# First silu ahead of chunk 4's high part, transposed combine weights behind up product 5, and one subtraction of chunk 1 on GpSimd

## The chip, the cores and the metric

The kernel runs on all 8 cores of one Trainium2 chip. Two cores share a batch row: each computes everything for its 256 tokens up to the last attention and writes its own 128 tokens. The cores do not talk to each other. The metric is the device time of the slowest core, in microseconds.

## What is computed

Six blocks are added to a residual stream x of 4 x 256 x 256 float32. The two MoE blocks matter here.

```python
x = x + 0.5 * moe(layernorm(x))            # first stage of this text
x = x + rope_attention(layernorm(x))
x = x + 0.5 * moe(layernorm(x))            # the same MoE weights again, "second stage"
x = x + 0.5 * lora_moe(layernorm(x))
x = x + marked_attention(layernorm(x))
x = x + 0.5 * lora_moe(layernorm(x))

def moe(xt):                               # 256 tokens x 256, 16 experts of 176, shared part of 352
    scores = sigmoid(xt @ gate_w.T)        # best 2 of 4 groups, then the best 4 experts
    combine = weights of those 4, divided by their sum, else 0
    h1, h3 = xt @ W1[e].T, xt @ W3[e].T
    y = sum over e of (silu(h1) * h3 * combine[:, e]) @ W2[e].T
    z = (silu(xt @ Ws1.T) * (xt @ Ws3.T)) @ Ws2.T
    return y + z
```

## The kernel before

Every product of the MoE is made in bfloat16 from float32 data split in two: a high part (the rounded value) and a low part (what rounding left). A product is three matmuls: high by high, low by high, high by low. The MoE's hidden units (352 shared, padded to 384, and 16 x 176) are cut into CH = 25 chunks of 128, the first SC = 3 of them shared. The weights of a chunk are 128 x 768 float32: two up matrices (for h1 and h3) and one down matrix, 256 columns each.

**How the weights are split.** SyncE loads chunk after chunk into 10 staging slots; the load of chunk c + 10 waits until chunk c is fully split (`is_split`). ScalarE makes the high part of a chunk (`w_hi<-scratch`, L1376, one instruction of 768 columns), called `split` in the code. GpSimd then makes the low part (`w_lo<-scratch,w_hi`, L1362) in three subtractions of 256 columns, parts 1 and 2 for the up product, part 3 for the down product. Chunk 1 (`BY_VECTOR`) is an exception: VectorE casts it (L1393) and subtracts it (L1397), each in one instruction. This is done once, in the first stage; the second stage finds the split weights in SBUF.

**What happens to a chunk.** TensorE makes up product c, in the first stage in two parts: the high part of product c + 1 (8 matmuls, `up_high`), then the low part of product c (4 matmuls, `up_low`). ScalarE takes the silu of h1 (L469). VectorE multiplies with h3 (`gated`: L347 for the three shared chunks, L349 for the others); this also frees the PSUM buffer, of which there are SLOTS = 4, so that up product c waits for gate product c - 4 (semaphore `h_free`). For the routed chunks VectorE then multiplies with the transposed combine weights (`combined`, L354). ScalarE rounds the result to ghi (L478), VectorE makes glo, the rest (`gated_low`, L361), and TensorE makes the down product (L572, 6 matmuls, `down`), which waits for glo(c).

**The combine weights.** VectorE computes them in `routing` (L393 to L438) from the scores, and the gate products 0 to 4 and glo(0) to glo(2) are written by hand between its steps. At the chunk of `COMB_AT` (6 in the first stage, 8 in the second) TensorE transposes them (`combT`, L598) and VectorE can begin `combined(3)`.

**The order is written out by hand.** Each engine's program is one list; nothing is scheduled at run time. On TensorE the first stage's down products 0 to 2 follow up products 3 to 5, and from chunk 7 on down product c - 4 follows low up product c. On ScalarE the functions silu, ghi (`high`) and `split` alternate. `AHEAD` = 2 says how far silu and gate products run ahead of `combined`.

## Time and profile before

| | |
|---|---|
| median of 3 runs | 204.99 us (204.8 to 205.52) |
| profiled execution, its own time | 204.57 us |
| its span on the slowest core (6) | 202.8 us |
| spans of the 8 cores | 201.5 to 202.8 us |
| busy share of the span: TensorE | 90% |
| VectorE, ScalarE, GpSimd | 66%, 52%, 32% |

The profile is of one execution. The span runs from the first to the last instruction of a core; the time of the execution is longer by what lies around it. Shares are over the whole span: GpSimd works mainly in the first stage, up to 58.65 us. A matmul is listed with about 0.27 us, but they are pipelined and one is issued every 0.11 us, so the starts are what to read. "Idle before" is the time that an engine did nothing ahead of an instruction, with what ended it.

### The profile page before, as it was taken

How to read it: one execution, taken by the hardware profiler on the slowest of the kernel's cores; microseconds unless marked ns; L12 is line 12 of the kernel's file. 1: busy time of each engine (PE TensorE's matmuls, PEld its weight loads, DVE VectorE, ACT ScalarE, POOL GpSimd, SP SyncE). 2: the span in 40 equal slices, each digit the busy share in tenths (PEclk: the TensorE clock that was granted, in tenths of full speed). 3: DMA queues.
4: the chain of work that ended last, by engine and by line, in shares of the span. 5: the costliest groups of instructions: out<-in, count | busy, mean ns of one | idle time of the engine just before them, and what ended most of it. 6: DMA issues, size and time to landing. Idle time of an engine off the chain costs nothing.

```text
span 202.8 us, 4241 instructions; the slowest of 8 cores (201.5 to 202.8 us)
## 1 busy us (share of the span) xinstructions
PE 182.8 (90%) x1594; PEld 140.1 (69%) x1601; DVE 132.8 (66%) x374; ACT 104.6 (52%) x245; POOL 63.9 (32%) x97
## 2 busy tenths in 40 slices
PE   7887999999998988998989999999999988898772
PEld 2565878888875545776558888888887746357540
DVE  3659286756676679995357559464556578888652
ACT  2489297676445177995326235334244104569420
POOL 2489999999951023000010000000000104700010
PEclk9999999999999999998799999999999999999998
DMA  5999996798000000000000000000000000000000
GB/s 97 301 290 322 350 268 184 228 320 248 0 0 3 0 0 0 5 3 0 0 5 0 3 0 0 3 0 0 5 0 0 3 0 0 0 0 3 3 0 27
DMA packets 4772, 13.54 MB, mean 67 GB/s; under 512 B 656, under 2 KB 1296, under 8 KB 4624
## 3 DMA queue, kind: packets, MB, share of 16 engines
q1 hardware_dynamic: 4752, 13.27, 22.1%
q8 instruction: 13, 0.21, 0.4%
q14 instruction: 7, 0.06, 0.1%
HBM read 13.14 MB, written 0.13 MB: 65 GB/s over the span
## 4 chain that ended last, share of the span: by engine, by line
PE 61%; DVE 20%; ACT 9%; issue 4%; DMA 4%; SPq 1%; POOL 0%; ACTq 0%; DVEq 0%
PE pp L520 28%; PE pp L572 15%; DMA scratch<-in_wall 4%; ACT scratch L743 3%; PE pp L277 2%; ACT scratch L752 2%; DVE scratch L709 2%; PE pp L864 2%; PE pp L995 2%; DVE nmax L703 2%; DVE xn L252 1%; PE pp L809 1%; DVE stats L236 1%; PE pp L779 1%; PE pp L822 1%
## 5 line engine op out<-in xcount | busy, mean ns | idle before, releaser
L520 PE MATMUL pp<-xT_hi,w_hi 128*128 128x256 bf16 x200 | 49.9, 273 | 2.0 <-DVE g L347 0.7
L1362 POOL TENSOR_TENSOR w_lo<-scratch,w_hi 128x256 bf16<-128x256 f32 x72 | 50.2, 734 | 3.5 <-ACT w_hi L1376 3.5
L520 PE MATMUL pp<-xT_lo,w_hi 128*128 128x256 bf16 x200 | 49.5, 272 | 0.0
L520 PE MATMUL pp<-xT_hi,w_lo 128*128 128x256 bf16 x200 | 42.3, 273 | 0.4 <-POOL w_lo L1362 0.3
L270 POOL TENSOR_TENSOR lnt<-lnt 128x2 f32<-128x2 f32 (+1 forms) x6 | 4.1, 690 | 114.1 <-DVE lnt L242 114.1
L469 ACT ACTIVATE silu<-pp 128x256 f32<-128x256 f32 x50 | 18.8, 380 | 29.9 <-PE pp L520 29.9
L349 DVE TENSOR_TENSOR QKT<-silu,pp 128x256 f32<-128x256 f32 x44 | 18.5, 421 | 22.4 <-ACT silu L469 22.2
L572 PE MATMUL pp<-w_hi,ghi 128*128 128x256 bf16 x100 | 27.2, 272 | 2.1 <-DVE glo L361 2.1
L478 ACT ACTIVATE ghi<-g 128x256 bf16<-128x256 f32 x50 | 20.6, 413 | 12.9 <-DVE g L354 10.5
L572 PE MATMUL pp<-w_hi,glo 128*128 128x256 bf16 x100 | 27.2, 272 | 0.0
L572 PE MATMUL pp<-w_lo,ghi 128*128 128x256 bf16 x100 | 27.2, 272 | 0.0
L361 DVE TENSOR_TENSOR glo<-g,ghi 128x256 bf16<-128x256 f32 x50 | 24.6, 491 | 0.4
L354 DVE TENSOR_TENSOR g<-QKT,pp 128x256 f32<-128x256 f32 x44 | 18.3, 416 | 8.1 <-PE pp L598 8.1
L520 PEld LDWEIGHTS pp<-xT_hi,w_hi 128*128 128x128 bf16 x200 | 19.3, 98 | 6.0 <-ACT xT_hi L458 1.5
L1376 ACT ACTIVATE w_hi<-scratch 128x768 bf16<-128x768 f32 x24 | 20.1, 836 | 3.8 <-DMA scratch<-in_wall 3.7
L520 PEld LDWEIGHTS pp<-xT_hi,w_lo 128*128 128x128 bf16 x200 | 19.6, 98 | 3.1 <-POOL w_lo L1362 0.9
L520 PEld LDWEIGHTS pp<-xT_lo,w_hi 128*128 128x128 bf16 x200 | 19.5, 99 | 2.3
L743 ACT ACTIVATE scratch<-pp,nmax 128x256 f32<-128x256 f32 (+1 forms) x48 | 17.5, 493 | 3.0 <-DVE nmax L703 3.0
L277 PE MATMUL pp<-w_hi 128*128 128x512 bf16 x64 | 16.8, 379 | 0.5 <-issue 0.2
L703 DVE TENSOR_REDUCE nmax<-pp 128x4 f32<-128x1024 f32 (+1 forms) x12 | 12.4, 1041 | 2.8 <-PE pp L809 2.6
L822 PE MATMUL pp<-cf,scratch 128*128 128x128 f32 x80 | 12.0, 278 | 1.6 <-DVE scratch L709 1.5
L709 DVE TENSOR_TENSOR scratch<-pp,scratch 128x512 bf16<-128x512 f32 x20 | 13.0, 684 | 0.4 <-ACT scratch L752 0.2
(189 smaller groups left out, 285.9 us busy)
## 6 DMA issues: line engine op xcount, KB each, us to landing
scratch<-in_wall SPq DMA_DIRECT2D x25, 384.0 KB, 7.3
wm<-in_wmisc SPq DMA_DIRECT2D x1, 2312.0 KB, 13.1
cf<-in_const_f SPq DMA_DIRECT2D x1, 353.0 KB, 4.4
x<-in_x SPq DMA_DIRECT2D x2, 128.0 KB, 2.1
cb<-in_const_bf SPq DMA_DIRECT2D x1, 224.0 KB, 4.5
out<-x_own SPq DMA_DIRECT2D x1, 128.0 KB, 1.9
cf<-in_const_f SPq DMA_DIRECT2D x1, 72.0 KB, 3.5
gate<-in_gate SPq DMA_DIRECT2D x1, 16.0 KB, 4.2
```

The costliest lines, as they stand in the source:

```text
L277: nc.tensor.matmul(ps, src[:, 0:P], src[:, P:P + 512], start=True, stop=True)
L349: nc.vector.tensor_tensor(u_s[n % (2 * SLOTS)], silu_s[n % SLOTS], h3(n), ALU.mult).then_inc(S["h_free"], 1)
L354: nc.vector.tensor_tensor(g_s[n % SLOTS], u_s[n % (2 * SLOTS)], psC, ALU.mult).then_inc(S["g"], 1)
L361: nc.vector.tensor_tensor(glo_s[s], g_s[n % SLOTS], ghi_s[s], ALU.subtract).then_inc(S["glo"], 1)
L469: nc.scalar.activation(silu_s[n % SLOTS], h1(n), ACT.Silu).then_inc(S["silu"], 1)
L478: nc.scalar.activation(ghi_s[n % G_SLOTS], g_s[n % SLOTS], ACT.Copy).then_inc(S["ghi"], 1)
L520: return nc.tensor.matmul((h1(c), h3(c))[m], w[:, at], xs[:, k * SEQ:(k + 1) * SEQ], start=first, stop=last, skip_group_check=(c == 0 or S ...
L572: mm = nc.tensor.matmul(psY[q], tile(g[s], q, P), w[:, at], start=(S is moe[1] and c == n == 0), stop=(c == CH - 1 and n == 2), skip_group ...
L709: nc.vector.tensor_tensor(PT_lo[m % 4], psPT[m % 3], PT_hi[m % 4], ALU.subtract).then_inc(S["PT_lo"], 1)
L743: e = nc.scalar.activation(Pr[q][:, (2 * a + c) * nk:(2 * a + c + 1) * nk], psS[q][:, a * 512 + c * nk:a * 512 + (c + 1) * nk], ACT.Exp, b ...
L1362: nc.gpsimd.tensor_tensor(w_lo[:, at], tile(w_stage[c % STAGES], m), w_hi[:, at], ALU.subtract).then_inc(w_lo_done, 1)
L1376: nc.scalar.activation(w_hi[:, c * CW:(c + 1) * CW], w_stage[c % STAGES], ACT.Copy).then_inc(w_hi_done, 1)
```

## The change

There are five edits. On ScalarE silu 0 is issued ahead of the high part of chunk 4. On VectorE glo(1) moves up, directly behind gate product 2, and glo(2) ahead of gate product 4; this is in `routing`, which both stages use. On TensorE the transposes of the first stage move from behind up product 6 to behind up product 5, and ahead of down product 2. Of chunk 1, GpSimd now subtracts the down part, between chunk 0 and chunk 2, and VectorE only the two up parts. The semaphore `vector_split` now counts 1 at VectorE's cast and 2 at its subtraction; the high part of up product 1 waits for 1 (`up_high` itself is unchanged), so for the cast alone. The loop of the down products is also written in another way; the order of the instructions that comes out of it differs only in the place of the transposes.

```diff
-COMB_AT = 6, 8
+COMB_AT = 5, 8
...
         def is_split(eng, c, part=3):
             if c == BY_VECTOR:
-                eng.wait_ge(vector_split, 1)
+                eng.wait_ge(vector_split, 2)
+                if part == 3:
+                    eng.wait_ge(w_lo_done, 4)
             else:
-                eng.wait_ge(w_lo_done, 3 * (c - (c > BY_VECTOR)) + part)
+                eng.wait_ge(w_lo_done, 3 * (c - (c > BY_VECTOR)) + (c > BY_VECTOR) + part)
...
             gated(2)
+            gated_low(1)
             link(nc.vector.tensor_reduce(wsum_ps, te(wts), axis=AX, op=ALU.add))
...
-            gated_low(1)
+            gated_low(2)
             gated(4)
-            gated_low(2)
...
             nc.scalar.preload_act_table(ACT.Silu)
-            split(range(EARLY, EARLY + 1))
...
             silu(0)
+            split(range(EARLY, EARLY + 1))
...
-                if S is moe[0] and SC <= c < 2 * SC:
-                    down(c - SC)
                 if c == COMB_AT[moe.index(S)]:
...
-                if c >= lag and not (S is moe[0] and c - lag < SC):
+                if S is moe[0]:
+                    if SC <= c < 2 * SC:
+                        down(c - SC)
+                    elif 2 * SC <= c < CH - 1 and c - lag >= SC:
+                        down(c - lag)
+                elif c >= lag:
                     down(c - lag)
-            for c in range(CH - lag, CH):
+            for c in range(CH - lag - (S is moe[0]), CH):
                 down(c)
...
+            def low(c, m):
+                at = slice(c * CW + m * D, c * CW + (m + 1) * D)
+                nc.gpsimd.tensor_tensor(w_lo[:, at], tile(w_stage[c % STAGES], m), w_hi[:, at],
+                                        ALU.subtract).then_inc(w_lo_done, 1)
+
             for n, c in enumerate(c for c in range(CH) if c != BY_VECTOR):
                 pool.wait_ge(w_hi_done, n + 1)
                 for m in range(3):
-                    at = slice(c * CW + m * D, c * CW + (m + 1) * D)
-                    nc.gpsimd.tensor_tensor(w_lo[:, at], tile(w_stage[c % STAGES], m), w_hi[:, at],
-                                            ALU.subtract).then_inc(w_lo_done, 1)
+                    low(c, m)
+                if n == 0:
+                    pool.wait_ge(vector_split, 1)
+                    low(BY_VECTOR, 2)
...
             def split_high():
                 dve.wait_ge(ld_w[BY_VECTOR], 16)
-                link.free(nc.vector.tensor_copy(w_hi[:, at], w_stage[BY_VECTOR]))
+                nc.vector.tensor_copy(w_hi[:, chunk], w_stage[BY_VECTOR]).then_inc(vector_split, 1)
             def split_low():
-                link.wait()
-                nc.vector.tensor_tensor(w_lo[:, at], w_stage[BY_VECTOR], w_hi[:, at], ALU.subtract).then_inc(vector_split, 1)
+                dve.wait_ge(vector_split, 1)
+                nc.vector.tensor_tensor(w_lo[:, up_part], w_stage[BY_VECTOR][:, 0:2 * D], w_hi[:, up_part],
+                                        ALU.subtract).then_inc(vector_split, 1)
```

**TensorE, first stage, behind low up product 5.** `xT_hi,w_lo` is a low up product, `w_hi,ghi` begins a down product, `cf,comb` are the transposes. Before:

```order
L520 MATMUL pp<-xT_hi,w_lo 128x256 [waits w_lo_done]
L520 MATMUL pp<-xT_hi,w_lo 128x256 x3
L572 MATMUL pp<-w_hi,ghi 128x256 [waits moe0_glo,w_lo_done]
L572 MATMUL pp<-w_lo,ghi 128x256
L572 MATMUL pp<-w_hi,glo 128x256
L572 MATMUL pp<-w_hi,ghi 128x256
L572 MATMUL pp<-w_lo,ghi 128x256
L572 MATMUL pp<-w_hi,glo 128x256
L520 MATMUL pp<-xT_hi,w_hi 128x256 [waits moe0_h_free,w_hi_done]
L520 MATMUL pp<-xT_lo,w_hi 128x256
L520 MATMUL pp<-xT_hi,w_hi 128x256
```

With the change:

```order
L522 MATMUL pp<-xT_hi,w_lo 128x256 [waits w_lo_done]
L522 MATMUL pp<-xT_hi,w_lo 128x256 x3
L598 MATMUL pp<-cf,comb 128x128 [waits moe0_comb]
L598 MATMUL pp<-cf,comb 128x128
L574 MATMUL pp<-w_hi,ghi 128x256 [waits moe0_glo,w_lo_done]
L574 MATMUL pp<-w_lo,ghi 128x256
L574 MATMUL pp<-w_hi,glo 128x256
L574 MATMUL pp<-w_hi,ghi 128x256
L574 MATMUL pp<-w_lo,ghi 128x256
L574 MATMUL pp<-w_hi,glo 128x256
L522 MATMUL pp<-xT_hi,w_hi 128x256 [waits moe0_h_free,w_hi_done]
L522 MATMUL pp<-xT_lo,w_hi 128x256
```

The two transposes now stand between low up product 5 and down product 2.

**VectorE, first stage, the end of the routing.** `g<-silu,pp` is gate product 2, `QKT<-silu,pp` are gate products 3, 4 and 5, `comb` the combine weights, `g<-QKT,pp` the first combined gates. Before:

```order
L431 TENSOR_TENSOR rsmall<-pp,score 128x32 [waits dve_steps]
L347 TENSOR_TENSOR g<-silu,pp 128x256 [waits moe0_silu,dve_steps]
L433 TENSOR_REDUCE pp<-rsmall 128x2
L434 RECIPROCAL pp<-pp 128x2 [waits dve_steps]
L349 TENSOR_TENSOR QKT<-silu,pp 128x256 [waits moe0_silu,dve_steps]
L438 TENSOR_TENSOR comb<-rsmall,pp 128x256
L361 TENSOR_TENSOR glo<-g,ghi 128x256 [waits moe0_ghi]
L349 TENSOR_TENSOR QKT<-silu,pp 128x256 [waits moe0_silu]
L361 TENSOR_TENSOR glo<-g,ghi 128x256 [waits moe0_ghi]
L354 TENSOR_TENSOR g<-QKT,pp 128x256 [waits moe0_h_free,moe0_combT]
L349 TENSOR_TENSOR QKT<-silu,pp 128x256 [waits moe0_silu]
```

With the change:

```order
L433 TENSOR_TENSOR rsmall<-pp,score 128x32 [waits dve_steps]
L349 TENSOR_TENSOR g<-silu,pp 128x256 [waits moe0_silu,dve_steps]
L363 TENSOR_TENSOR glo<-g,ghi 128x256 [waits moe0_ghi]
L436 TENSOR_REDUCE pp<-rsmall 128x2
L437 RECIPROCAL pp<-pp 128x2 [waits dve_steps]
L351 TENSOR_TENSOR QKT<-silu,pp 128x256 [waits moe0_silu,dve_steps]
L441 TENSOR_TENSOR comb<-rsmall,pp 128x256
L363 TENSOR_TENSOR glo<-g,ghi 128x256 [waits moe0_ghi]
L351 TENSOR_TENSOR QKT<-silu,pp 128x256 [waits moe0_silu]
L356 TENSOR_TENSOR g<-QKT,pp 128x256 [waits moe0_h_free,moe0_combT]
L351 TENSOR_TENSOR QKT<-silu,pp 128x256 [waits moe0_silu]
```

glo(1) moved over the sum, its reciprocal, gate product 3 and comb; glo(2) moved over gate product 4.

**ScalarE, first stage, from the scores on.** `w_hi<-scratch` with `ld_w4` is the high part of chunk 4. Before:

```order
L463 ACTIVATE score<-pp 128x32 [waits moe0_logits]
L464 ACT_TABLE_LOAD
L1376 ACTIVATE w_hi<-scratch 128x768 [waits ld_w4]
L469 ACTIVATE silu<-pp 128x256 [waits moe0_up] x2
L478 ACTIVATE ghi<-g 128x256 [waits moe0_h_free]
L1376 ACTIVATE w_hi<-scratch 128x768 [waits ld_w5]
L1376 ACTIVATE w_hi<-scratch 128x768 [waits ld_w6]
```

With the change:

```order
L465 ACTIVATE score<-pp 128x32 [waits moe0_logits]
L466 ACT_TABLE_LOAD
L470 ACTIVATE silu<-pp 128x256 [waits moe0_up]
L1387 ACTIVATE w_hi<-scratch 128x768 [waits ld_w4]
L470 ACTIVATE silu<-pp 128x256 [waits moe0_up]
L479 ACTIVATE ghi<-g 128x256 [waits moe0_h_free]
L1387 ACTIVATE w_hi<-scratch 128x768 [waits ld_w5]
```

Silu 0 and the high part of chunk 4 have changed places; silu 1 stays behind both.

## Rows read from the trace of the kernel before

**Rows 1.** The cores: span, mean granted TensorE clock.
```profile
core 2: 201.9 us, clock 0.999
...
core 6: 202.8 us, clock 0.987
```

**Rows 2.** Chain that ended last, by time: start us, us, what.
```profile
13.61 0.84 ACT w_hi L1376
...
44.47 0.66 PE pp L572 x6
45.13 1.31 PE pp L520 x12
```

**Rows 3.** TensorE matmuls by time, core 6: start, us, instruction, [idle before].
```profile
15.39 0.27 PE L520 MATMUL pp<-xT_hi,w_hi 128*128 128x256 bf16 x1 [0.42 <-DVE g L347]
...
20.60 0.27 PE L572 MATMUL pp<-w_hi,ghi 128*128 128x256 bf16 x1 [1.37 <-DVE glo L361]
...
22.12 0.60 PE L520 MATMUL pp<-xT_hi,w_lo 128*128 128x256 bf16 x4
...
24.52 0.38 PE L598 MATMUL pp<-cf,comb 128*128 128x128 f32 x2
24.74 0.27 PE L520 MATMUL pp<-xT_hi,w_hi 128*128 128x256 bf16 x1
...
26.62 0.27 PE L572 MATMUL pp<-w_hi,ghi 128*128 128x256 bf16 x1 [0.41 <-DVE glo L361]
```

**Rows 4.** ScalarE by time, core 6, same columns.
```profile
14.36 0.64 ACT L469 ACTIVATE silu<-pp 128x256 f32<-128x256 f32 x2
15.28 0.42 ACT L478 ACTIVATE ghi<-g 128x256 bf16<-128x256 f32 x1 [0.28 <-DVE g L347]
```

**Rows 5.** VectorE by time, core 6, same columns.
```profile
9.15 1.22 DVE L339 TENSOR_TENSOR xT_lo<-xTf,xT_hi 128x256 bf16<-128x256 f32 x2
10.30 0.95 DVE L1397 TENSOR_TENSOR w_lo<-scratch,w_hi 128x768 bf16<-128x768 f32 x1
...
14.82 0.42 DVE L347 TENSOR_TENSOR g<-silu,pp 128x256 f32<-128x256 f32 x1 [1.17 <-ACT silu L469]
...
15.80 0.65 DVE L361 TENSOR_TENSOR glo<-g,ghi 128x256 bf16<-128x256 f32 x1
...
18.59 0.42 DVE L347 TENSOR_TENSOR g<-silu,pp 128x256 f32<-128x256 f32 x1
...
19.70 0.41 DVE L438 TENSOR_TENSOR comb<-rsmall,pp 128x256 f32<-128x256 f32 x1
20.03 0.42 DVE L361 TENSOR_TENSOR glo<-g,ghi 128x256 bf16<-128x256 f32 x1
...
24.94 0.42 DVE L354 TENSOR_TENSOR g<-QKT,pp 128x256 f32<-128x256 f32 x1 [3.68 <-PE pp L598]
```

**Rows 6.** GpSimd by time, core 6, same columns.
```profile
7.52 2.24 POOL L1362 TENSOR_TENSOR w_lo<-scratch,w_hi 128x256 bf16<-128x256 f32 x3 [2.54 <-ACT w_hi L1376]
10.73 47.92 POOL L1362 TENSOR_TENSOR w_lo<-scratch,w_hi 128x256 bf16<-128x256 f32 x69 [0.97 <-ACT w_hi L1376]
```

**Rows 7.** GpSimd's last subtraction, core 6.
```profile
57.80 0.85 POOL L1362 TENSOR_TENSOR w_lo<-scratch,w_hi 128x256 bf16<-128x256 f32 x1
```

**Rows 8.** TensorE at the stage's end, core 6.
```profile
58.72 0.60 PE L520 MATMUL pp<-xT_hi,w_lo 128*128 128x256 bf16 x4
...
61.00 0.27 PE L572 MATMUL pp<-w_hi,ghi 128*128 128x256 bf16 x1 [0.28 <-DVE glo L361]
```

**Rows 9.** GpSimd on core 2, by time.
```profile
11.25 48.40 POOL L1362 TENSOR_TENSOR w_lo<-scratch,w_hi 128x256 bf16<-128x256 f32 x69 [0.34 <-ACT w_hi L1376]
```

**Rows 10.** TensorE on core 2, same place as Rows 8.
```profile
59.09 0.60 PE L520 MATMUL pp<-xT_hi,w_lo 128*128 128x256 bf16 x4
```

**Rows 11.** Second stage, VectorE, core 6.
```profile
105.12 0.76 DVE L339 TENSOR_TENSOR xT_lo<-xTf,xT_hi 128x256 bf16<-128x256 f32 x2
...
119.12 0.42 DVE L354 TENSOR_TENSOR g<-QKT,pp 128x256 f32<-128x256 f32 x1 [4.39 <-PE pp L598]
```

More of the change, by code:

```diff
@@ L1388, in _ @@
         def _(dve):
-            at = slice(BY_VECTOR * CW, (BY_VECTOR + 1) * CW)
+            chunk = slice(BY_VECTOR * CW, (BY_VECTOR + 1) * CW)
+            up_part = slice(BY_VECTOR * CW, BY_VECTOR * CW + 2 * D)
             def split_high():
                 dve.wait_ge(ld_w[BY_VECTOR], 16)
-                link.free(nc.vector.tensor_copy(w_hi[:, at], w_stage[BY_VECTOR]))
+                nc.vector.tensor_copy(w_hi[:, chunk], w_stage[BY_VECTOR]).then_inc(vector_split, 1)
             def split_low():
-                link.wait()
-                nc.vector.tensor_tensor(w_lo[:, at], w_stage[BY_VECTOR], w_hi[:, at], ALU.subtract).then_inc(vector_split, 1)
+                dve.wait_ge(vector_split, 1)
+                nc.vector.tensor_tensor(w_lo[:, up_part], w_stage[BY_VECTOR][:, 0:2 * D], w_hi[:, up_part],
+                                        ALU.subtract).then_inc(vector_split, 1)
             nc.vector.memset(zeros, 0.0).then_inc(warm_up, 1)
```

## The prediction

> **What bounds the kernel now.** I read first the spans of the cores, then the chain that ended last, then each engine by time. The slowest core, 6, takes 202.8 us, with a mean granted clock of 0.987 against core 2's 0.999 [rows 1]; the profiled execution took 204.57 us, so 1.77 us lie outside that span. The median of the runs is 204.99 us, 0.42 us above the profiled one. The chain in order of time begins on ScalarE (high part of chunk 4 at 13.61 us) and then, from the middle of the first stage on, is TensorE alone: six down matmuls in 0.66 us, twelve up matmuls in 1.31 us, 1.97 us a chunk without a gap [rows 2]. What TensorE loses in this stage it loses before that, in waits for VectorE: 0.42 us at 15.39 us (gate product 0, which frees the PSUM buffer of up product 4), 1.37 us at 20.60 us (down product 1 for glo(1)), 0.41 us at 26.62 us (down product 3 for glo(3)) [rows 3]. The last follows from the transposes of the combine weights standing at 24.52 us, behind up product 6: VectorE has comb written at 20.11 us and then idles 3.68 us for them [rows 3, 5].
>
> GpSimd runs beside all this and is nearly a second bound. Its first three subtractions take 2.24 us, it idles 0.97 us, and then makes 69 without a gap in 47.92 us [rows 6]: 23 chunks, 2.08 us each, against TensorE's 1.97. It starts ahead and loses 0.11 us a chunk. Low up product 24 needs the second of chunk 24's three parts. The third starts at 57.80 us [rows 7], so the second is in place at about 57.90 us (with some 0.1 us for its end and the semaphore); TensorE takes it at 58.72 us [rows 8]. The reserve is 0.82 us. I call this number R.
>
> **The change on ScalarE.** Silu 0 takes the place of the high part of chunk 4, 13.61 instead of 14.36 us, 0.75 us earlier [rows 2, 4]. Two silus occupy 0.64 us, each 0.36, so one holds the engine 0.28 us: the high part starts at 13.89 and is 0.28 us late, silu 1 at 14.64 us, no earlier than now, ghi(0) behind it at 14.92 instead of 15.28 us. The gate product 0 on VectorE goes from 14.82 to 14.07 us; it idled 1.17 us there, so it is free [rows 5]. Yet glo(0) waits for ghi(0): it starts 0.36 us earlier, not 0.75. From there VectorE's routing is a chain of its own without gaps, so the stage's VectorE chain moves by 0.36 us. TensorE gains at 15.39 us about 0.55 us (the high part of chunk 4, done at 14.73, lets up product 4 start at 14.8), and then waits again at up product 5, which needs gate product 1 from the same chain. So 0.36 us is what is kept.
>
> **On VectorE.** glo(1) now stands directly behind gate product 2. That one starts at 18.59 us, 18.23 with the shift; the next instruction follows one of this size after 0.33 us (comb at 19.70, glo(1) at 20.03), so glo(1) starts at 18.57 instead of 20.03: 1.46 us earlier, and so does down product 1, at 19.14 instead of 20.60 us [rows 3, 5]. What is behind it pays: the comb write is pushed by 0.33 and pulled by 0.36, so it stays at about 19.7 us. glo(2) goes ahead of gate product 4; both are needed later than they are made.
>
> **On TensorE.** From down product 1 on it runs without a wait. Low up product 5 starts at 22.12 - 1.46 = 20.66 us and takes four issues of 0.11, so the transposes come at 21.10 us, where comb has been there for a microsecond: 3.42 us earlier than 24.52. VectorE follows them by 0.42 us now [rows 3, 5], so the first combined gate is at 21.52 us. TensorE then does the transposes (0.22 us, from 24.52 to the next up matmul at 24.74 [rows 3]), down product 2 (0.66), two up products (2.62) and is at down product 3 at 24.6 us instead of 26.62; glo(3) now comes 1.5 us behind the first combined gate, at 23.1 us, so the third wait is gone too. TensorE is 2.02 us ahead in the steady part.
>
> **On GpSimd.** The extra 128x256 subtraction is put between chunk 0 and chunk 2. It costs 0.63 us (from start to start, 2.24 us for three) to 0.85 us [rows 6, 7] and falls into an idle time of 0.97 us that waits for the high part of chunk 2, so I take nothing for it; without that cover it would be 0.63 us for everything behind it. On core 2 the idle time is only 0.34 us, so 0.3 us stick out there [rows 9]. The high part of chunk 4, late by 0.28 us, is done at 14.73; GpSimd reaches chunk 4 at about 10.73 + 6 x 0.69 = 14.87 us: covered by 0.06 us after the 0.08 us that GpSimd follows ScalarE by. In the other direction VectorE's low subtraction loses a third of its 0.95 us [rows 5]; GpSimd's first subtraction of chunk 2 runs beside it, so up to 0.3 us may come back. I take 0 for the sum, with bounds of -0.3 and +0.6.
>
> The two VectorE subtractions that make xT_lo take 1.22 us here, with GpSimd at work, and 0.76 us in the second stage, with GpSimd idle [rows 5, 11]: 0.46 us of waiting. The Trainium skill says of this (SBUF — State Buffer, "Who interferes with whom") that a VectorE instruction with two SBUF inputs and a GpSimd one that reads SBUF exclude each other, the second waiting for the whole of the first. By that rule the added subtraction, which stands beside these two, costs one such wait more; the trace agrees that they slow each other.
>
> Up product 1 no longer waits for the low subtraction on VectorE (its wait is now for the cast alone), which frees about 0.6 us of TensorE at 11.3 us; it ends in the wait at up product 4, which is still set by ScalarE. The loads of the weights are gated by GpSimd's subtractions, which do not move. In the second stage comb moves 0.33 us later; VectorE waits 4.39 us for the transposes there [rows 11], so: nothing.
>
> **The sum.** TensorE could be 2.02 us earlier at low up product 24, at 56.70 us, but GpSimd has the part only at 57.90: it will wait 1.2 us there, a wait that is not in the trace now, and gains R = 0.82 us. Behind it stands silu 24, the last gates and the last down products, in which TensorE already waits for VectorE [rows 8]; that tail hangs on up product 24 and moves with it. 204.57 - 0.82 = 203.75 us for such an execution, 204.99 - 0.82 = 204.2 us for the median.
>
> **The rivals.**
>
> *A. The whole of it arrives.* GpSimd gets faster (fewer collisions with VectorE, the shorter low subtraction) so that R no longer caps. All 2.02 us would give 203.0 us; 0.3 us above R gives 203.9. For it: up to 0.3 us is plausible. Against more: 69 subtractions back to back have no idle time to give.
>
> *B. The slowest core is one without a reserve.* On core 2 GpSimd started its long row at 11.25 us and ended at 59.65; a part, 0.70 us on average, before that is 58.95, and about 59.05 with the semaphore; TensorE took it at 59.09 [rows 9, 10]. Its reserve is nil, so core 2 stays at 201.9 us or, with 0.3 us sticking out, 202.2. Core 6 is slowest now because it lost time after the stage: from low up product 24 to its end it takes 144.1 us, core 2 takes 142.8, 1.3 us less [rows 1, 8, 10], together with the lower clock. If core 2 is the one that loses those 1.3 us in an execution, it ends at 203.2 to 203.5 instead of 202.8: no gain, 204.7 to 205.4 us. With one core in eight so placed, and others between, this is the way to "no change".
>
> *C. GpSimd is pushed beyond its reserve.* The added subtraction misses its gap (0.63 us), waits for one xT_lo subtraction (0.61), and the late high part of chunk 4 adds 0.28: 1.52 us, 0.70 more than R. Then the stage ends later than now, by 0.7 us: 205.7 us. It decides from a push of 0.82 us on. For it: the order of instructions allows each of the three. Against: the gap of 0.97 us on core 6 covers the first, and the others overlap rather than add.
>
> *D. The early part does not deliver.* If glo(1) or comb came late, TensorE would be less than 2 us ahead; but it needs only 0.82 of the 2.02, so more than half of the chain may fail and the median is still 204.2 us. If only the 0.36 us of ScalarE's reordering were left, it would be 204.6 us. Against this: the rows of VectorE have no idle time between the gate product 0 and comb that the new order could lengthen, and comb has a microsecond to spare.
>
> **How the numbers follow.** The forecast gets 0.5, A 0.12, B 0.25, C 0.08, D in its bad form 0.05. A measurement of this kernel tells about 0.3% from no change, 0.6 us. The likeliest case's own range is 203.8 to 204.6 us (GpSimd's bounds of -0.3 and the half of +0.6); some 85% of it and all of A lie beyond 0.6 us of gain, so faster 0.55; same takes B, D, and what is left of the forecast, 0.37; C is slower, 0.08. The range for 8 in 10 goes from 203.5 us (A's nearer part) to 205.1 us (most of B).
>
> **What would show it.** On TensorE in the new profile: the waits of 1.37 and 0.41 us gone or under 0.5 us together; the transposes near 21.1 us; a new wait for GpSimd at the end of the first stage, about 1.2 us in all, spread over the last chunks. On ScalarE silu 0 directly behind the table load, near 13.6 us. On GpSimd the long row starting near 10.7 us on a core like 6 and the last subtraction starting near 57.8 us: this is the number on which the forecast stands. If it starts at 58.6 us or later, C is right; if TensorE does not wait for GpSimd, the early part failed; if the stage is shorter on most cores but the slowest is one whose GpSimd began late, B.

## The result and the profile after

| | before | with the change |
|---|---|---|
| median of 22 executions each | 205.18 us (203.97 to 225.49) | 204.53 us (203.31 to 226.06) |
| ratio | | 0.9956, 95% interval 0.9935 to 0.9977 |
| profiled execution, its own time | 204.57 us | 205.3 us |
| its span on the slowest core (6) | 202.8 us | 203.5 us |
| median span of a core, over all executions | 202.1 us | 201.4 us |

The change makes the kernel 0.44% faster, 0.9 us of 205.18 by the ratio and 0.65 us by the medians; forecast were 204.2 us and a gain of 0.82. The few executions near 226 us, with cores at a mean granted clock of 0.81 to 0.86, and one of the kernel before at 207.48 us are left out of the ratio.

The profiled execution of the changed kernel is not one of the short ones, and the first view says why. The cores, as in [rows 1]:

```profile
core 2: 200.9 us, clock 0.999
...
core 6: 203.5 us, clock 0.986
```

Core 6 is 2.6 us longer than core 2. The engines of core 6 in two stretches (window, its length, busy time and instruction count of TensorE, its weight loads, VectorE, ScalarE and GpSimd, granted clock, share and GB/s of the DMA):

```profile
90.00:95.20 5.20, 4.02 (x77) 3.29 (x76) 4.47 (x9) 4.53 (x15) 0.00 (x0) 1.00 0.01 3
95.20:98.60 3.40, 3.40 (x9) 2.55 (x10) 0.14 (x1) 0.00 (x0) 0.00 (x0) 0.51 0.00 0
```

For 3.4 us, long after the stage that was changed, its TensorE was granted 0.51 of full speed, the lower level of 1.2 GHz; in the 5.2 us before, at 1.00, it was busy for 4.02 us. Core 6 of before has the same hole from 95.0 to 98.4 us; core 2 has none. So the slowest core has to be compared with care, and where tenths matter I take the median over the eight cores of the profiled execution. These medians are worked out from the traces and counted from the end of ScalarE's table load, at which silu 0 becomes possible, because cores begin at slightly different times (on core 6 that end is at 13.59 us before and 14.47 us after; its start-up was late by 0.9 us, which hides its gain).

| median of 8 cores, us after the table load | before | after | forecast of the shift | measured |
|---|---|---|---|---|
| silu 0 starts | 0.76 | 0.01 | -0.75 | -0.75 |
| glo(0) starts | 2.20 | 1.81 | -0.36 | -0.40 |
| glo(1) starts / takes | 6.40 / 0.42 | 5.06 / 0.86 | -1.46 / 0 | -1.34 / +0.44 |
| down product 1 | 6.96 | 6.06 | -1.46 | -0.90 |
| transposes of comb | 10.89 | 8.02 | -3.42 | -2.87 |
| TensorE's wait for GpSimd at low up product 24 | 0 | 0.80 | 1.2 in all | 0.80 |
| low up product 24, in us of the trace | 59.22 | 58.58 | -0.82 | -0.64 |
| from there to the next layernorm's first statistics | 4.13 | 4.14 | 0 | +0.01 |

TensorE of core 6, beginning and end of the stage, as in [rows 3] and [rows 8]:

```profile
18.35 0.27 PE L522 MATMUL pp<-xT_hi,w_hi 128*128 128x256 bf16 x1 [0.34 <-DVE g L349]
...
20.53 0.27 PE L574 MATMUL pp<-w_hi,ghi 128*128 128x256 bf16 x1 [0.70 <-DVE glo L363]
22.05 0.60 PE L522 MATMUL pp<-xT_hi,w_lo 128*128 128x256 bf16 x4
22.49 0.38 PE L598 MATMUL pp<-cf,comb 128*128 128x128 f32 x2
...
57.15 0.61 PE L522 MATMUL pp<-xT_hi,w_lo 128*128 128x256 bf16 x4
...
59.21 0.61 PE L522 MATMUL pp<-xT_hi,w_lo 128*128 128x256 bf16 x4 [0.80 <-POOL w_lo L1365]
...
61.51 0.27 PE L574 MATMUL pp<-w_hi,ghi 128*128 128x256 bf16 x1 [0.38 <-DVE glo L363]
```

The wait of 1.37 us at down product 1 is halved to 0.70, not gone. The wait of 0.41 us at down product 3 is gone. The transposes stand directly behind low up product 5. And low up product 24 now waits 0.80 us for GpSimd; on six of the eight cores this wait is 0.80 us, on cores 0 and 4 it is 0.35 and 0.45. The chain that ended last says the same; in [rows 2] it was TensorE's from the middle of the stage:

```profile
7.76 0.85 ACT w_hi L1387
8.68 50.49 POOL w_lo L1365 x72
59.16 0.05 issue
59.21 0.62 PE pp L522 x4
...
59.86 0.39 ACT silu L470
...
60.94 0.43 DVE glo L363
61.37 0.14 issue
61.51 1.83 PE pp L574 x15
63.33 0.02 issue
63.36 0.77 DVE stats L238 x2
```

GpSimd's row of subtractions is now the stage, from 8.7 to 59.2 us. Its own rows have become one, without any idle time inside (in [rows 6] it was 3, 0.97 us of idle time, and 69):

```profile
8.68 51.29 POOL L1365 TENSOR_TENSOR w_lo<-scratch,w_hi 128x256 bf16<-128x256 f32 x73 [2.35 <-ACT w_hi L1387]
```

ScalarE, as in [rows 4]. Silu 0 stands directly behind the table load, and ghi(0) starts 1.28 us after silu 0; before it was 1.69 us after the table load:

```profile
14.48 0.38 ACT L470 ACTIVATE silu<-pp 128x256 f32<-128x256 f32 x1
14.77 0.83 ACT L1387 ACTIVATE w_hi<-scratch 128x768 bf16<-128x768 f32 x1
15.50 0.38 ACT L470 ACTIVATE silu<-pp 128x256 f32<-128x256 f32 x1
15.76 0.42 ACT L479 ACTIVATE ghi<-g 128x256 bf16<-128x256 f32 x1
```

VectorE, as in [rows 5]:

```profile
10.31 1.70 DVE L341 TENSOR_TENSOR xT_lo<-xTf,xT_hi 128x256 bf16<-128x256 f32 x2
...
19.19 0.42 DVE L349 TENSOR_TENSOR g<-silu,pp 128x256 f32<-128x256 f32 x1
19.52 0.86 DVE L363 TENSOR_TENSOR glo<-g,ghi 128x256 bf16<-128x256 f32 x1
...
21.07 0.41 DVE L441 TENSOR_TENSOR comb<-rsmall,pp 128x256 f32<-128x256 f32 x1
...
22.91 0.42 DVE L356 TENSOR_TENSOR g<-QKT,pp 128x256 f32<-128x256 f32 x1 [0.75 <-PE pp L598]
```

glo(1) takes 0.86 us where it took 0.42 in [rows 5]. GpSimd beside it:

```profile
19.43 0.67 POOL L1365 TENSOR_TENSOR w_lo<-scratch,w_hi 128x256 bf16<-128x256 f32 x1
...
20.06 0.85 POOL L1365 TENSOR_TENSOR w_lo<-scratch,w_hi 128x256 bf16<-128x256 f32 x1
```

A subtraction of GpSimd began at 19.43 us, 0.09 us ahead of glo(1). glo(1) ended at 20.38, 0.32 us behind the start of GpSimd's next one: it was held to about the end of the first one, and then GpSimd's next was stretched to 0.85 us. In the kernel before, glo(1) began at 20.03 [rows 5], as one of GpSimd's subtractions was about to end, and passed without delay. The Trainium skill states the mechanism (SBUF — State Buffer, "Who interferes with whom"): a VectorE instruction with two SBUF inputs and a GpSimd instruction that reads SBUF exclude each other, and whichever is issued first keeps the other out to its end. The trace agrees, with +0.44 us on glo(1), and so does the pair of subtractions that makes xT_lo: its second one takes 0.89 us on all eight cores, beside the added subtraction, and 0.41 us on all eight before.

### The profile page after: what moved, and what is told of

It reads as the page before. It is cut to its first block, busy times and chain, and to the rows that moved or that the text cites. A ratio compares the mean times of both kernels' runs of the same rounds, so it can differ in the third digit from the quotient of the medians.

```text
span 203.5 us, 4250 instructions; the slowest of 8 cores (200.9 to 203.5 us)
## 1 busy us (share of the span) xinstructions
PE 183.7 (90%) x1601; PEld 139.8 (69%) x1601; DVE 135.0 (66%) x374; ACT 104.5 (51%) x245; POOL 65.0 (32%) x98
## 4 chain that ended last, share of the span: by engine, by line
PE 43%; POOL 25%; DVE 16%; ACT 7%; issue 3%; DMA 3%; SPq 1%; ACTq 0%; DVEq 0%
POOL w_lo L1365 25%; PE pp L522 16%; PE pp L574 9%; DMA scratch<-in_wall 3%; ACT scratch L748 3%; PE pp L279 2%; ACT scratch L757 2%; DVE scratch L714 2%; PE pp L869 2%; PE pp L1000 2%; DVE nmax L708 1%; DVE xn L254 1%; PE pp L814 1%; DVE stats L238 1%; PE pp L784 1%
## 5 line engine op out<-in xcount | busy, mean ns | idle before, releaser
L1365 POOL TENSOR_TENSOR w_lo<-scratch,w_hi 128x256 bf16<-128x256 f32 x73 | 51.3, 740 | 2.3 <-ACT w_hi L1387 2.3
L363 DVE TENSOR_TENSOR glo<-g,ghi 128x256 bf16<-128x256 f32 x50 | 26.0, 521 | 0.7 <-ACT ghi L479 0.4
L279 PE MATMUL pp<-w_hi 128*128 128x512 bf16 x71 | 18.1, 379 | 0.0
```

The lines of the kernel that those rows point to most:

```text
L279: nc.tensor.matmul(ps, src[:, 0:P], src[:, P:P + 512], start=True, stop=True)
L363: nc.vector.tensor_tensor(glo_s[s], g_s[n % SLOTS], ghi_s[s], ALU.subtract).then_inc(S["glo"], 1)
L1365: nc.gpsimd.tensor_tensor(w_lo[:, at], tile(w_stage[c % STAGES], m), w_hi[:, at], ALU.subtract).then_inc(w_lo_done, 1)
```

## The experiments

Theory M, mine: the early edits put TensorE about 2 us ahead, and GpSimd's row caps the gain at its reserve. Rivals: the early edits deliver too little (E), and the added subtraction on GpSimd takes the reserve (G). The experiments ran in three groups, each beside the kernel before (205.49, 205.53 and 205.58 us).

**All but the GpSimd part.** The kernel before with the edits on ScalarE, on glo and on the transposes; VectorE subtracts all of chunk 1 as before.

> The change without its GpSimd part: silu 0 first, glo(1) and the transposes early, but VectorE subtracts all of chunk 1 as before. Theory (GpSimd's row of subtractions caps the gain, and the added one pushes that row by about 0.2 us): low up product 24 starts about 0.2 us earlier than with the full change (mean over the cores 58.65 us), at 58.4 us; TensorE still waits for GpSimd there, 0.6 to 0.8 us; time about 0.2 us below the full change. Rival (the relief of VectorE is what the gain needs, since up product 1 then waits for the cast alone): this kernel loses 0.4 us or more of the gain, and its stage ends later than that of the full change.

204.86 us, ratio 0.9962 (0.9935 to 0.9988), as the full change. By medians over the cores down product 1 comes at 5.74 (full change 6.06), low up product 24 at 44.46 (44.70), with the same wait of 0.80 us for GpSimd on seven of the eight cores. On the eighth GpSimd sat idle for 1.74 us ahead of chunk 5, whose high part came late, and its product 24 came 2.3 us later than on the others. Over all executions the median span of a core is 201.4 us, as with the full change. So the cap is there without the added subtraction, the early edits bring the whole gain, and the GpSimd part adds nothing that these times show. The 0.32 us at down product 1 are not its price either: glo(0) took 0.43 us on the median core here and 0.72 us in the full change. Nor are the 0.24 us at product 24: counted from the end of the high part of chunk 2, it comes at 47.69 us here and at 47.62 in the full change.

**Another order of GpSimd's subtractions.** Low up product 24 needs two parts of its chunk, while the down parts are needed four chunks later. So GpSimd takes each down part two chunks late, and those of chunks 20 to 24 last; the number of subtractions is the same.

```diff
+LOW_ORDER = [(0, 0), (0, 1), (0, 2), (1, 2), (2, 0), (2, 1), (2, 2)]
+for c in range(3, CH):
+    LOW_ORDER += [(c, 0), (c, 1)] + [(c - 2, 2)] * (5 <= c < 22)
+LOW_ORDER += [(c, 2) for c in range(20, CH)]
...
-                eng.wait_ge(w_lo_done, 3 * (c - (c > BY_VECTOR)) + (c > BY_VECTOR) + part)
+                eng.wait_ge(w_lo_done, 1 + max(LOW_ORDER.index((c, m)) for m in range(part)))
```

> The full change, and GpSimd's 73 subtractions in another order: the down part of chunk c is made two chunks later (from chunk 3 on), those of chunks 20 to 24 behind the up parts of chunk 24. Same instructions, no more work. Theory (GpSimd caps the gain): TensorE's waits for GpSimd near the stage's end are gone, low up product 24 starts about 56.7 to 57.1 us instead of 58.65, and the time falls by another 1.2 to 1.6 us against the full change, to about 203.0 to 203.3 us. Rival (the wait for GpSimd is only a symptom, and VectorE, ScalarE or the later weight loads would hold the stage anyway): under 0.3 us more, with another releaser in front of the up products.

> The change without its GpSimd part, and the down parts held back as in the run before. Theory: with the cap gone a push of GpSimd by 0.2 us no longer matters, so within 0.15 us of the run with the GpSimd part (low up product 24 at 56.7 to 57.1 us). Rival (VectorE's relief counts in the early part): slower than that by 0.3 us or more, with low up product 24 later by as much.

With the full change: 204.07 us, ratio 0.9924 (0.989 to 0.9958). Without the GpSimd part: 204.3 us, 0.9939 (0.9911 to 0.9967). In both low up product 24 comes at 43.26 us after the table load, 1.44 us ahead of the change and 1.82 ahead of before, and nothing waits there. That is the cap, shown by lifting it. But the expected 1.2 to 1.6 us of further gain, to 203.0 to 203.3 us, did not come: of the 1.44 us the stage keeps only 0.79 (its end goes from 48.85 to 48.06), because from low up product 24 to the end it now takes 4.79 us instead of 4.14. VectorE in that tail (core 5 of the first of the two; GpSimd is still busy to 59.67):

```profile
57.78 0.73 DVE L367 TENSOR_TENSOR glo<-g,ghi 128x256 bf16<-128x256 f32 x1
58.44 0.41 DVE L355 TENSOR_TENSOR QKT<-silu,pp 128x256 f32<-128x256 f32 x1
...
59.10 0.85 DVE L367 TENSOR_TENSOR glo<-g,ghi 128x256 bf16<-128x256 f32 x1
```

```profile
15.10 44.57 POOL L1369 TENSOR_TENSOR w_lo<-scratch,w_hi 128x256 bf16<-128x256 f32 x64 [0.29 <-ACT w_hi L1390]
```

The held down parts are subtracted beside the last glos, and these two are 0.31 and 0.43 us longer than the free 0.42 us.

**Four subtractions fewer on GpSimd.** VectorE, which has idle time in the steady part, takes the down parts of chunks 8, 11, 14 and 17. Tried with the full change, on the kernel before alone, and with the early edits only.

```diff
+VECTOR_DOWN = (8, 11, 14, 17)
...
+                if S is moe[0] and n + 4 in VECTOR_DOWN:
+                    low_down(n + 4)
```

> The full change, and VectorE subtracts the down parts of chunks 8, 11, 14 and 17, in the idle time ahead of a gate product; GpSimd has 69 subtractions instead of 73, in their old order. Theory (GpSimd caps the gain, and a GpSimd still at work behind low up product 24 makes each glo subtraction of the tail 0.2 to 0.5 us longer, which took back 0.65 us in the run with the held down parts): TensorE's wait for GpSimd (0.8 us) is gone, low up product 24 starts about 57.2 us (58.6 with the change, medians of the cores), GpSimd ends near 57 us, and the tail from there to the end of the stage is back at 4.14 us (4.79 in that run), so the stage ends 0.6 us before that run and the time is 1.2 to 1.7 us below the full change, about 203.2 us. Rival (the tail is longer because TensorE arrives earlier than VectorE can follow): the tail stays at 4.7 us or more, and the time is no better than with the held down parts.

> The kernel before, and VectorE subtracts the down parts of chunks 8, 11, 14 and 17. Theory (before the change GpSimd was not the bound: TensorE had 0.8 us of reserve): nothing, low up product 24 within 0.1 us of 59.2 us and the time within 0.2 us of the kernel before. Rival (relief of GpSimd is worth something by itself, through fewer collisions with VectorE): 0.3 us or more faster.

> The change without its GpSimd part, and VectorE subtracts the down parts of chunks 8, 11, 14 and 17. Theory (the GpSimd part of the change only costs, 0.2 to 0.3 us where GpSimd is the bound, and nothing where it is not): the same as the run with the full change and these four parts on VectorE, within 0.15 us. Rival (the GpSimd part helps once the cap is gone, since up product 1 no longer waits for VectorE's subtraction): 0.3 us or more slower than that run.

With the full change 203.88 us, 0.9923 (0.989 to 0.9956), from seven executions. On the kernel before 205.54 us, 1.0004 (0.9983 to 1.0025). With the early edits only 204.05 us, 0.9937 (0.9912 to 0.9963). GpSimd ends 1.8 us earlier in all three (46.2 to 46.3 us after the high part of chunk 2, 48.08 before), and only where TensorE is ahead does anything come of it: the relief alone brings nothing, with the full change the stage ends 1.70 us earlier than before (47.51, before 49.21), with the early edits only 1.82 us (47.39). Against the full change's 48.85 us the first is 1.34 us, inside the expected 1.2 to 1.7; the time, 203.88 us, did not come down to the expected 203.2. The tail is 4.13 us again, as GpSimd has finished before it; VectorE and TensorE on core 5 of the first one:

```profile
58.49 0.42 DVE L369 TENSOR_TENSOR glo<-g,ghi 128x256 bf16<-128x256 f32 x1
...
59.58 0.42 DVE L369 TENSOR_TENSOR glo<-g,ghi 128x256 bf16<-128x256 f32 x1
```

```profile
57.86 0.60 PE L536 MATMUL pp<-xT_hi,w_lo 128*128 128x256 bf16 x4
...
60.14 0.27 PE L588 MATMUL pp<-w_hi,ghi 128*128 128x256 bf16 x1 [0.27 <-DVE glo L369]
```

**More work on GpSimd.** GpSimd subtracts all three parts of chunk 1, VectorE none.

```diff
...
-                    low(BY_VECTOR, 2)
+                    for m in range(3):
+                        low(BY_VECTOR, m)
...
```

> The full change, but GpSimd subtracts all three parts of chunk 1, VectorE none: two more subtractions of 0.63 us at the head of GpSimd's row. Theory: the row and the end of the stage move by 1.26 us, less up to 0.3 us since VectorE's subtraction no longer collides, so low up product 24 starts at 59.6 to 59.9 us (58.65 with the change) and the time is 0.9 to 1.3 us above the full change, that is slower than the kernel before by 0.1 to 0.6 us. Rival (GpSimd is not the bound): within 0.3 us of the full change.

205.38 us, 0.9991 (0.9965 to 1.0016), and the median span of a core is 202.1 us, that of the kernel before: the gain is gone, but the expected loss of 0.1 to 0.6 us against the kernel before did not come. GpSimd ends 49.13 us after the high part of chunk 2 (the change 48.38, before 48.08), and the end of the stage moves from 48.85 to 49.34 us. The row moved by 0.75 us where 1.0 to 1.3 was expected: chunk 2 starts 1.4 us later on it, but its three subtractions take 1.88 us instead of 2.51, as none of them stands beside VectorE's xT_lo pair and subtraction any more. Row on core 0:

```profile
8.44 52.09 POOL L1363 TENSOR_TENSOR w_lo<-scratch,w_hi 128x256 bf16<-128x256 f32 x75 [2.99 <-ACT w_hi L1386]
```

The early part is as good as in the change (down product 1 at 6.08, the transposes at 8.04), and the wait for GpSimd at product 24 is again 0.80 us. That number does not show how hard the cap presses; the steps from one low up product to the next do (medians over the cores, us, worked out from the starts; the last is that from product 23 to 24):

| kernel | last nine steps |
|---|---|
| before | 1.96 1.97 1.96 1.97 1.96 1.97 1.96 1.96 1.09 |
| the change | 1.96 1.97 1.96 1.97 1.96 1.97 2.02 2.07 2.06 |
| chunk 1 on GpSimd | 1.97 2.03 2.07 2.07 2.07 2.07 2.06 2.07 2.07 |
| held down parts | 1.96 1.97 1.96 1.97 1.96 1.97 1.96 1.96 1.09 |

1.96 us is TensorE's own step, 2.07 is three subtractions of GpSimd. The last step is short by nature, as no high part of a next product stands in it, so most of the cap falls there. In the change TensorE is paced by GpSimd for the last three steps, with 0.06, 0.11 and 0.97 us lost; with chunk 1 on GpSimd it is paced for eight, and the early lead is lost in them.

**Each edit alone.** Silu 0 ahead of the high part of chunk 4; the two moves of glo; the transposes behind up product 5; the GpSimd part.

```diff
-COMB_AT = 6, 8
+COMB_AT = 5, 8
...
-                if S is moe[0] and SC <= c < 2 * SC:
-                    down(c - SC)
...
+                if S is moe[0] and SC <= c < 2 * SC:
+                    down(c - SC)
```

(the third of them; the others are the pieces of the diff above)

> The kernel before with one edit: silu 0 ahead of the high part of chunk 4. Theory: VectorE's chain moves by 0.36 us from glo(0) on and everything on TensorE behind it with it; the waits of 1.37 and 0.41 us at down products 1 and 3 stay; low up product 24 starts 0.3 to 0.4 us earlier (59.19 before, mean of the cores), GpSimd's reserve still covers it on most cores; time 0.3 us below the kernel before. Rival (a high part that comes 0.28 us later delays GpSimd's chunk 4 and with it the end): low up product 24 not earlier.

> The kernel before with one edit: glo(1) directly behind gate product 2, glo(2) ahead of gate product 4. Theory: down product 1 starts 1.1 us earlier (about 20.0 us, mean of the cores, 21.08 before), the transposes too (23.9 instead of 25.01), the third wait stays; TensorE is 1.1 us ahead, more than GpSimd's reserve, so this edit alone gives most of the gain: low up product 24 at about 58.4 us, with a wait for GpSimd of 0.2 to 0.4 us ahead of it, time 0.6 to 0.8 us below the kernel before. Rival (the parts are needed together): under 0.3 us.

> The kernel before with one edit: the transposes behind up product 5, ahead of down product 2. Theory: the transposes come at 23.0 us instead of 25.01, the wait of 0.41 us at down product 3 goes, with the 0.16 us ahead of it that the pipeline hides, so low up product 24 starts 0.5 to 0.6 us earlier, no wait for GpSimd; down product 1 stays at 21.1 us. Time 0.4 to 0.6 us below the kernel before. Rival (TensorE waits for comb at the earlier place): a new wait ahead of the transposes and no gain.

> The kernel before with one edit: GpSimd subtracts the down part of chunk 1, VectorE the two up parts. Theory: up product 1 starts 0.4 to 0.6 us earlier on TensorE, and loses it again at up product 4; GpSimd's row ends 0.1 to 0.4 us later against the high part of chunk 2, inside its reserve; low up product 24 within 0.1 us of before and the time within 0.2 us. Rival (VectorE's relief moves the chain): 0.3 us or more faster.

| only | us | ratio (95%) | glo(0) takes | down product 1 | transposes | low up product 24 | end of stage |
|---|---|---|---|---|---|---|---|
| none | | | 0.62 | 6.96 | 10.89 | 45.08 | 49.21 |
| silu | 205.4 | 1.0009 (0.997 to 1.0048) | 0.43 | 6.38 | 10.30 | 44.49 | 48.62 |
| glo | 205.25 | 0.9975 (0.9946 to 1.0004) | 0.83 | 6.51 | 10.44 | 44.66 | 48.79 |
| transposes | 204.81 | 0.9969 (0.9942 to 0.9997) | 0.85 | 7.27 | 9.23 | 44.82 | 48.95 |
| GpSimd | 205.58 | 0.9997 (0.9971 to 1.0023) | 0.65 | 7.00 | 10.92 | 45.15 | 49.28 |

The five columns at the right are medians over the cores, the last four after the table load. The times of single edits are within their uncertainty of each other; the columns are sharper, but they hold what glo(0) happened to take in the one profiled execution. It ranges from 0.42 to 0.99 us over the cores of these executions, and by what it is longer everything behind it is later. None of the single edits makes TensorE wait for GpSimd at product 24 on the median core. The silu's part is 0.59 us, more than the 0.36 forecast: glo(0) starts 0.40 us earlier, and the other 0.19 is that it was free in this execution, on six of eight cores; in the full change, at the same place, it takes 0.72 us. That of the moved glo is 0.42 to 0.45, where 1.1 was expected: glo(1) is worth 1.10 us by its new place, less 0.44 for being held there and 0.21 for the longer glo(0). Down product 1 on a core of each of these two:

```profile
20.92 0.27 PE L572 MATMUL pp<-w_hi,ghi 128*128 128x256 bf16 x1 [1.37 <-DVE glo L361]
```

```profile
21.10 0.27 PE L572 MATMUL pp<-w_hi,ghi 128*128 128x256 bf16 x1 [0.69 <-DVE glo L361]
```

The wait at down product 1 is 1.37 us with the silu alone and 0.69 us with the glo alone, where 1.37 - 1.10 = 0.27 us should have been left. This separates the term: the residue is the glo's, not ScalarE's. The three columns sum to 0.59 + 0.42 + 0.26 = 1.27 us at low up product 24, while together they give 1.82 (without a cap). They add up once glo(0) is taken out: 0.40 for the silu, 1.10 - 0.44 = 0.66 for the moved glo, and 0.56 for the transposes (from down product 1 to low up product 24 it is 38.11 us with the transposes at their old place and 37.55 us at the new one, alone as in the kernels without a cap) make 1.62, and the 0.19 us of a free glo(0) brings it to 1.81. The GpSimd part alone gives nothing, and GpSimd's idle time inside its row goes from 0.90 us to 0.

## Why the prediction was right, and where a step missed

**Right: what bounds the stage after the change.** The prediction had GpSimd cap the gain at the end of the stage. On every core TensorE waits for it at low up product 24; with the cap lifted product 24 comes 1.44 us earlier, with more work on GpSimd the gain is lost, and relief of GpSimd without the early edits is worth nothing.

**Missed: down product 1, "1.46 us earlier".** Measured 0.90 us. The step priced glo(1) at its old 0.42 us. It stands 1.34 us earlier (glo(0) took 0.72 us on the median core, 0.62 before), and there GpSimd holds it, for 0.44 us, on all eight cores (0.85 to 0.86 us each; 0.42 on all eight before). Where glo(0) is free, as on most cores of the two kernels with held down parts, down product 1 comes at 5.71, 1.25 us earlier, and no core of any kernel has it before 5.70. The glo(0) with 0.65 us in [rows 5] showed the price of the same instruction when held; the prediction applied it to xT_lo and not to glo(1). The sign "the waits of 1.37 and 0.41 us gone or under 0.5 us together" missed with it: 0.70 us are left at down product 1. A part of them was in the prediction's own numbers: TensorE's arrival there hangs on the same VectorE chain, so the 0.36 us of the silu's reordering move it too, only 1.46 - 0.36 = 1.10 us of the wait could go, and 0.27 had to stay. The step that followed held: between down product 1 and the transposes TensorE takes 1.96 us, as forecast, the third wait is gone, and the transposes add the forecast 2.02 - 1.46 = 0.56 us.

**Missed in size: TensorE ahead by 2.02 us.** Measured 1.82 us without the cap, with the GpSimd part and without it. For the profiled execution of the full change the cap can be taken off by arithmetic: from the transposes to low up product 24 the uncapped kernel takes 43.26 - 7.67 = 35.59 us, so it would be at 8.02 + 35.59 = 43.61 us, 1.47 ahead of before, and is at 44.70. The cap costs 1.09 us, and the last three steps above give about the same, 1.14. The forecast wait of 1.2 us in all is close to that, but by luck, through two errors that partly cancel: TensorE is 0.55 us less far ahead, and GpSimd ends later than assumed.

**Missed in size: GpSimd's push, "0 for the sum".** Its last subtraction ends 0.30 us later after the high part of chunk 2 (48.38 instead of 48.08), inside the bounds of -0.3 and +0.6. The cover of 0.97 us was there, 0.90 on the median core, and was used up to the last 0.07: the subtraction collides with VectorE's xT_lo pair, which [rows 5] has at 1.22 us and the changed kernel at 1.70, so both are longer than their own price. Chunk 3's first subtraction starts 0.19 us later after the high part of chunk 2 than before (0.25 with the GpSimd part alone, no later without it), and from there to the end the row is 0.11 us longer. But the kernel without the added subtraction ends its row as late, at 48.44: from chunk 3 on it is 0.24 us longer, and on three of its cores it has a wait of up to 0.24 us for the high part of chunk 4, which silu 0 pushes back. Single cores lie between 47.5 and 48.8 us in the kernels before and after. So the added subtraction's share of the 0.30 us is not shown. GpSimd's reserve of 0.87 us (median over the cores of the profiled execution; 0.82 on core 6) less 0.30 leaves 0.57; measured at product 24, in us of the trace, is 0.64. How much is read depends on where one counts from, because product 24 now hangs on GpSimd, and GpSimd on the arrival of the weights: from the table load it is 0.38 us (45.08 to 44.70), from the end of the high part of chunk 2 the stage's end moves by 0.50 (52.27 to 51.77). The two starting points lie differently against each other from core to core and execution to execution. Over all executions the median span of a core fell by 0.7 us. So the profile of the median core puts the gain at 0.4 to 0.6 us, a little under the 0.82, while the executions put it at 0.65 to 0.9, and the interval of the ratio (0.5 to 1.3 us) holds the forecast.

**Right: the tail and the second stage.** 4.14 us for 4.13. From the end of the stage to the end of the kernel the median core takes 138.5 us in both.

**Two smaller points.** The sign for rival C, a last subtraction of GpSimd that starts at 58.6 us or later on a core like 6, is met by the letter: there it starts at 59.12 us. But all of that core is 0.9 us late from its start-up on, and on the median core the start moves by 0.25 us only, from 58.24 to 58.49. A moment of the trace was no sign, a distance from the table load would have been. And with its own bounds, -0.3 and half of +0.6, the likeliest case ran from 203.9 to 204.5 us, not from 203.8 to 204.6; nothing else hangs on that.

**The rivals.** A, that more than the reserve arrives, did not happen, but the kernels with four subtractions fewer show that such a gain is there to be had once GpSimd is relieved. B, that a slowest core without reserve keeps the time, did not show: all eight cores are capped, and core 2, which had no reserve in [rows 9, 10], is at low up product 24 at 58.30 us instead of 59.09. That its GpSimd began late in one execution was no property of that core. Which core is slowest is often decided by the clock, as on core 6: in 11 of the 20 executions with the change that count, and in 71 of 78 of the kernel before in the three groups, the slowest core had a mean granted clock under 0.99. C, GpSimd pushed past its reserve, is what chunk 1 wholly on GpSimd does, with no change of the time as result rather than a loss. D, the early part failing, happened by a quarter and cost nothing, since the cap lay lower.

Left open: how the time would move if GpSimd's start were later on some cores only. And the versions that beat both kernels (held down parts, 0.9924 and 0.9939; VectorE taking four down parts, 0.9923 and 0.9937) cannot be told from each other by their times; by the median core's stage the two with VectorE's four down parts are ahead (47.39 us without the GpSimd part, 47.51 with it, against 48.06), with a median span of a core of 200.5 and 200.7 us, beside 202.3 for the kernel before in their group.

## What to carry to other kernels

When two engines run side by side almost in step, work out the reserve of the second before pricing the edits on the first: here the second took back 1.1 us of 1.5 in the profiled execution, and giving it one more subtraction brought nothing. Price a moved VectorE instruction with two SBUF inputs at both of its durations, alone and held by GpSimd; which of them it gets can be worked out from how long after the start of a GpSimd subtraction it will start. Then relieve the second engine together with the first, with work that ends before the tail rather than in it.

## What the runs showed of the hardware

**A hold can be worked out from the phase.** GpSimd starts a subtraction every 0.63 us where nothing holds it. Behind comb, in five of the thirteen kernels, glo(1) starts 0.52 to 0.58 us after a start of GpSimd and takes 0.42 to 0.43 us on all 40 cores. Directly behind gate product 2, in the other eight, it starts 0.10 us after one (0.08 to 0.10 on 60 of 64 cores) and takes 0.84 to 0.87 us there. The four others are the test: at 0.04, 0.04 and 0.05 us it takes 0.91, at 0.24 us it takes 0.71. Over all 1595 glos of the thirteen profiled executions that start 0.05 to 0.50 us after one of GpSimd's starts, that distance and the duration make 0.94 to 0.96 us together. So the hold lasts until about 0.53 us after GpSimd's start, and the free 0.42 us follow. Of the 314 that start later than that after GpSimd's last start, 283 are free, and the others take up to 0.99 us. glo(0) has no fixed phase, and ranges from 0.42 to 0.99 us. With GpSimd idle, in the second stage, every glo takes 0.41 to 0.43 us (on all cores of the kernel before, the changed one and the one without the GpSimd part).

**Two rows nearly in step make the hold walk.** In the steady part TensorE's chunk takes 1.97 us and three of GpSimd's subtractions 2.08. On core 6 of the kernel before, glo(7) to glo(12) take 0.43, 0.53, 0.64, 0.74, 0.85 and 0.42 us: 0.11 us more from chunk to chunk, the difference of the two, until the hold falls back to nothing. Which place in that walk an instruction has, and not its own work, is its price.

**A taken-over subtraction is dear on VectorE too.** VectorE's four down parts beside GpSimd's row take twice the 0.42 us of a free 128x256 one (tile w_lo on VectorE, core 5: line, count, shortest, median and longest in ns, first and last start, form):

```profile
L374 DVE TENSOR_TENSOR w_lo<-scratch,w_hi x4: 885/886/887, 24.2 to 41.5; 128x256 bf16<-128x256 f32 x4
```

It paid because VectorE had idle time there and GpSimd none.

**GpSimd's reported durations overlap.** In the changed kernel the subtraction at 19.43 us is listed with 0.67 us and the next begins at 20.06, 0.63 us later. The Trainium skill says to time GpSimd by the spacing of starts and not by the reported span (Perfetto Trace Analysis, "GPSIMD Engine Instruction"); here the 73 durations add up to 54.06 us, 2.8 us more than the row's own 51.29 us from first start to last end.
